# First feed-forward layer in groups of four tiles, with all score products added up by TensorE

## The chip, the cores and the metric

The kernel runs on one core of a Trainium2 chip. A time is the device time of one execution in microseconds (us); the time of a kernel is the median of several runs. TensorE multiplies matrices (PE in the profile, its weight loads PEld), VectorE (DVE) and ScalarE (ACT) work on elements, GpSimd (POOL) helps, SyncE (SP) issues transfers. Each engine takes its instructions in the order in which they were written and waits at semaphores.

## The reference, cut to what matters

Two transformer blocks over x of shape (2, 1024, 128), float32. The change lies in the feed-forward part of the first block, which works on each token by itself: 16 tiles of 128 tokens. In it the 16 heads of one token attend to each other:

```python
h = rmsnorm(x, gamma1)                                   # x: modulated layer norm of the residual
q = (h @ Wq + bq).reshape(b, t, 16, 8)
kv = ((h @ Wdown + bdown) @ Wup + bup).reshape(b, t, 16, 16)
k, v = split(kv, 2, axis=-1)
att = softmax(einsum('bthd,btgd->bthg', q, k) / sqrt(8))  # 16 x 16 scores per token
out = einsum('bthg,btgd->bthd', att, v).reshape(b, t, 128)
x = x + (out @ Wo + bo)
h2 = rmsnorm(x, gamma2)
gate = softmax(h2 @ Wg + bg)                              # 8 experts, dense
x = x + einsum('btd,edf,bte->btf', h2, We, gate)
```

The result, times a gate, is added to the residual; then comes the second block.

## The kernel before

Tokens lie on the 128 partitions, one tile of 128 tokens after another (`X`, `HX`, `XH`); `hT` holds the transposed tokens. PSUM has eight banks of 512 float32 per partition. The stage in question is `heads()`, one function per engine, each with its queue order written out by hand; layer 0's attention comes before, layer 1's projection after.

Most steps go by halves of eight tiles (one batch each). The halves pass: residual and layer-norm statistics (DVE `statistics`, eight `bn_stats` and six small operations), root and standardising on ACT (`root`, `standardise`), modulation (first half on DVE, second on POOL), squares and root (ACT), inverse root (DVE `root_inverse`), scaling (ACT `scaled`), transposition by PE into bank 0 (L589) and copying by ACT (`keep_turned`, L935), the latent product (L602), and per tile the projection `qkv` (L610 to L612: query, its bias, key and value) into banks 6 and 7, copied by ACT to `QF` (L943). PE does all eight projections of a half before it goes on.

Then the 16 tiles go by eight pairs. For pair p, DVE `scores(p)` multiplies query and key of each head pair, 2048 elements per tile. For the first tile (L1181) they are laid out in planes by d and PE adds the planes with eight identity products of 256 columns (`add_scores`, L619); for the second (L1186) DVE adds them itself (L1187). `shifted` takes off the maxima (L1193 to L1196), ACT takes the exponential (L948), DVE `values(p)` multiplies with the values (L1206) and sums the weights, PE `add_values` adds 16 planes (L627), DVE `normalised` divides (L1213). There is one buffer for the score products (`PROD` 0, 1) and one for the value products (`PROD` 2, 3): `scores(p)` waits until `add_scores(p - 1)` is through, `values(p)` for `add_values(p - 1)`.

By halves again: turning (`turn_out`), the output product with its bias (L643, L644, eight products of 128 columns a group), `second_input` (L1226), POOL's addition to `X` (L1576, L1577), squares, root, scaling, turning (`turn_h2`), gates (L657), their softmax, and per tile the product with the eight experts (`experts`, L669, two products of 512 columns). `mixed` (L1249) adds two tiles' experts, weighted, to `X`, 16 operations. Then the statistics for layer 1 by halves, standardising (L817), transposition (L466), and the first projection (L484). The same normalisation by halves stands at the start of the kernel and before the second feed-forward layer.

Of the kernel before, what the change touches and what calls it, by code (L numbers as in the profile page):

```python
# [14 lines left out]
P = 128  # L15
B, S, D = 2, 1024, 128
H, HD = 16, 8
# [3 lines left out]
HALF = T // 2  # L21
LN0, LNF, LN1, LNG = range(4)
U = B * PAIRS
# [21 lines left out]
POOL_INIT = 1  # L45
# [22 lines left out]
def build(nc, io, out):  # L68
    ctx = ExitStack()
    with ctx:  # L70
# [25 lines left out]
        EPS = sb("EPS", [P, 2])  # L96
        W3 = sb("W3", [P, 2, P])
# [21 lines left out]
        WUP = sb("WUP", [L + 1, 2 * D])  # L119
        LT = sb("LT", [L + 1, T * P])  # L120
        FB = sb("FB", [1, 2, P])
# [60 lines left out]
        XG = over.enter_context(nc.sbuf_tensor("XG", [P, TB, D], F32))  # L182
# [34 lines left out]
        for n in """ln_var ln_std ln_scale ln_xhat rows_final wog_ready weg_ready x_loaded_0 x_loaded_1 f_mod f_sq f_rms f_rrms f_h f_hT_psum f_hT_copied  # L217
            f_lat f_lat_copied f_qkv f_qkv_copied f_a f_acc_a f_sub f_exp f_c f_acc_c f_out f_oT f_oT_copied f_o f_x2 f_h2 f_h2T f_h2T_copied f_gate f_gexp_in f_gexp f_xg f_y f_y_used g_hT g_hT_copied g_high g_split g_lg g_tanh_in g_tanh g_cw
            g_cw_out g_cw_in_0 g_cw_in_1 g_up g_gelu g_lo g_y g_y_read g_acc g_cur g_last g_last_added g_fin g_step g_pstep""".split():
            s[n] = sem(n)  # L220
# [46 lines left out]

        slots, had = [], {}
        for t in range(T):
            bank = (6, 2)[t % 2] if t < 4 else (4, 6, 2)[(t - 4) % 3]  # L270
            slots.append((bank, had.get(bank)))
            had[bank] = t
# [56 lines left out]
        later(WUP[0:L, :], io["L0_ffn_Wup"])  # L329
        later(WUP[L:L + 1, :], row(io["L0_ffn_bup"]))  # L330
        later(FB[0:1, 0, :], row(io["L0_ffn_bq"]))
        later(FB[0:1, 1, :], row(io["L0_ffn_bo"]))
# [94 lines left out]
        def _(pe):  # L427
# [157 lines left out]
            def heads():  # L585

                def turn(g, full):
                    for t in range(GT * g, GT * g + GT):
                        last = tr(PS[:, 0, P * (t % GT):P * (t % GT) + P], XH[:, t, :], IDF)  # L589
                    last.then_inc(full, 1)  # L590

                def turn_h(b):
                    for g in (2 * b, 2 * b + 1):
                        pe.wait_ge(s["f_h"], g + 1)
                        pe.wait_ge(s["f_hT_copied"], g)
                        turn(g, s["f_hT_psum"])

                def latents(b):
                    for g in (2 * b, 2 * b + 1):
                        pe.wait_ge(s["f_hT_copied"], g + 1)  # L600
                        pe.wait_ge(s["f_lat_copied"], g)
                        mm(PS[0:L, 1, :], FW[:, 1, 0:L], hT[:, group(g)], start=True, stop=True).then_inc(s["f_lat"], 1)  # L602

                def qkv(b):
                    for t in range(TB * b, TB * b + TB):
                        pe.wait_ge(s["f_lat_copied"], t // GT + 1)
                        if t >= 2:
                            pe.wait_ge(s["f_qkv_copied"], t - 1)
                        bank = 6 + t % 2
                        mm(PS[:, bank, 0:P], hT[:, P * t:P * t + P], FW[:, 0, :], start=True, stop=False)  # L610
                        mm(PS[:, bank, 0:P], ONES[0:1, :], FB[0:1, 0, :], start=False, stop=True)
                        mm(PS[:, bank, P:3 * P], LT[:, P * t:P * t + P], WUP[:, :], start=True, stop=True).then_inc(s["f_qkv"], 1)  # L612
# [17 lines left out]
                def turn_out(b):  # L630
                    for g in (2 * b, 2 * b + 1):
                        pe.wait_ge(s["f_out"], 2 * g + 2)
                        pe.wait_ge(s["f_oT_copied"], g)
                        turn(g, s["f_oT"])

                def out_product(b):
                    for g in (2 * b, 2 * b + 1):
                        pe.wait_ge(s["f_oT_copied"], g + 1)
                        pe.wait_ge(s["f_x2"], g)
                        for t in range(GT):  # L640
                            o = PS[:, 1, P * t:P * t + P]
                            at = 512 * g + P * t
                            mm(o, hT[:, at:at + P], FW[:, 2, :], start=True, stop=False)  # L643
                            last = mm(o, ONES[0:1, :], FB[0:1, 1, :], start=False, stop=True)  # L644
                        last.then_inc(s["f_o"], 1)

                def turn_h2(b):
                    for g in (2 * b, 2 * b + 1):
                        pe.wait_ge(s["f_h2"], g + 1)
                        pe.wait_ge(s["f_h2T_copied"], g)  # L650
                        turn(g, s["f_h2T"])

                def gates(b):
                    pe.wait_ge(s["f_h2T_copied"], 2 * b + 2)
                    for t in range(TB):
                        at = S * b + P * t
# [3 lines left out]
                def experts(t):  # L660
                    bank, before = slots[t]
                    if t == 0:
                        pe.wait_ge(s["weg_ready"], 1)
                    if before is None:
                        pe.wait_ge(s["f_sub"] if bank == 2 else s["f_out"] if bank == 4 else s["f_qkv_copied"], (T if bank == 6 else TB))
                    else:
                        pe.wait_ge(s["f_y_used"], before + 2 - before % 2)
                    for hf in range(2):
                        last = mm(PS[:, bank + hf, :], hT[:, P * t:P * t + P],  # L669
# [4 lines left out]
                turn_h(0)  # L674
                latents(0)
                qkv(0)
                add_scores(0)
                turn_h(1)
                latents(1)
                qkv(1)  # L680
                add_scores(1)
                for p in range(4):
                    add_scores(p + 2)
                    add_values(p)
                add_scores(6)
                turn_out(0)
                out_product(0)
                add_values(4)
                add_scores(7)
                add_values(5)  # L690
                turn_h2(0)
                gates(0)
                add_values(6)
                experts(0)
                experts(1)
                add_values(7)
                experts(2)
                experts(3)
                turn_out(1)
                experts(4)  # L700
                experts(5)
                pe.wait_ge(s["f_gexp_in"], 1)
                out_product(1)
                experts(6)
                experts(7)
                turn_h2(1)
                gates(1)
# [966 lines left out]
```

## Time and profile before

| | |
|---|---|
| median of 3 runs | 1543.9 us (1542.57 to 1544.29) |
| profiled execution | 1538.83 us, its span 1537.1 us |
| PE busy | 1207.6 us (79%), mean granted clock 0.903 |
| DVE busy | 1116.7 us (73%) |
| ACT busy | 871.2 us (57%) |
| POOL busy | 246.7 us (16%) |
| chain that ended last | PE 54%, DVE 26%, issue 10%, ACT 7% |

A float32 product appears as two MATMUL instructions, so x16 of `add_scores` are eight products. The busy time of a group in a row runs to the end of its last instruction; the next group can start a little earlier. The granted clock is in parts of 2.4 GHz: 0.50 is 1.2 GHz.

### The profile page before, as it was taken

How to read it: one execution, taken by the hardware profiler on the slowest of the kernel's cores; microseconds unless marked ns; L12 is line 12 of the kernel's file. 1: busy time of each engine (PE TensorE's matmuls, PEld its weight loads, DVE VectorE, ACT ScalarE, POOL GpSimd, SP SyncE). 2: the span in 40 equal slices, each digit the busy share in tenths (PEclk: the TensorE clock that was granted, in tenths of full speed). 3: DMA queues.
4: the chain of work that ended last, by engine and by line, in shares of the span. 5: the costliest groups of instructions: out<-in, count | busy, mean ns of one | idle time of the engine just before them, and what ended most of it. 6: DMA issues, size and time to landing. Idle time of an engine off the chain costs nothing.

```text
span 1537.1 us, 20417 instructions
## 1 busy us (share of the span) xinstructions
PE 1207.6 (79%) x6858; PEld 645.4 (42%) x6858; DVE 1116.7 (73%) x2225; ACT 871.2 (57%) x1336; POOL 246.7 (16%) x305
## 2 busy tenths in 40 slices
PE   2658888884977796573777777777859999999998
PEld 2312222222656563230111111111348777787786
DVE  5777878743479654568888888887247777877786
ACT  2426666674310112250677777777447878778786
POOL 7220000001000101020000000000022233233322
PEclk9859999996679796885899999999859999999999
DMA  6011111100000000001000100100003111221111
GB/s 182 12 34 32 37 32 38 28 8 2 1 0 0 0 1 0 0 9 29 23 21 22 28 20 23 28 15 6 5 0 81 31 56 30 55 55 29 56 34 49
DMA packets 69410, 42.86 MB, mean 28 GB/s; under 512 B 49432, under 2 KB 58460, under 8 KB 67132
## 3 DMA queue, kind: packets, MB, share of 16 engines
q1 hardware_dynamic: 69308, 41.56, 11.1%
q8 instruction: 56, 0.92, 0.3%
q14 instruction: 46, 0.38, 0.2%
HBM read 23.76 MB, written 1.18 MB: 16 GB/s over the span
## 4 chain that ended last, share of the span: by engine, by line
PE 54%; DVE 26%; issue 10%; ACT 7%; SPq 1%; DMA 1%; POOL 1%; DVEq 0%; ACTq 0%; POOLq 0%
PE PS L550 13%; PE PS L516 10%; DVE NMA L1148 8%; PE PS L744 5%; PE PS L746 4%; PE PS L745 4%; PE PS L531 3%; ACT HMH L1018 2%; PE PS L627 2%; ACT XH L1015 2%; DVE PROD L1206 2%; DVE X L1249 2%; PE PS L669 2%; DVE HML L1438 2%; DVE PROD L1181 1%
## 5 line engine op out<-in xcount | busy, mean ns | idle before, releaser
L871 ACT ACTIVATE PB<-PS 128x1024 f32<-128x1024 f32 (+1 forms) x448 | 415.2, 932 | 179.9 <-PE PS L531 111.8
L516 PE MATMUL PS<-KT,QT 64*128 64x512 bf16 (+3 forms) x896 | 175.4, 382 | 171.9 <-DVE NMA L1148 115.0
L1148 DVE TENSOR_REDUCE NMA<-PS 128x1 f32<-128x512 f32 x384 | 247.4, 686 | 60.8 <-PE PS L516 58.2
L1438 DVE TENSOR_TENSOR HML<-XH,HMH 128x512 fp32r<-128x512 f32 x256 | 196.2, 780 | 79.4 <-ACT HMH L1018 72.0
L550 PE MATMUL PS<-PB,VA 128*32 128x512 f32 (+3 forms) x1792 | 253.1, 563 | 0.9 <-ACT PB L871 0.5
L516 PEld LDWEIGHTS PS<-KT,QT 64*128 64x128 bf16 x896 | 50.6, 93 | 425.5 <-DVE NMA L1148 198.6
L1015 ACT ACTIVATE XH<-PS,B 128x512 f32<-128x512 f32 x256 | 184.4, 720 | 27.4 <-PE PS L746 27.4
L1018 ACT ACTIVATE HMH<-PS,B 128x512 fp32r<-128x512 f32 x256 | 185.9, 726 | 0.0
L1148 DVE TENSOR_REDUCE NMB<-PS 128x1 f32<-128x512 f32 x256 | 164.9, 686 | 10.8 <-PE PS L516 10.6
L531 PE MATMUL PS<-QT,KT 64*128 64x512 bf16 (+3 forms) x896 | 164.8, 358 | 4.2 <-ACT PB L871 3.5
L1597 POOL TENSOR_TENSOR hT<-hT,HX 128x512 f32<-128x512 f32 x64 | 95.0, 1485 | 262.8 <-DVE HX L1447 262.7
L1145 DVE CUSTOM_DVE_ANT_0 HX<-PS,CAUSAL 128x128 f32<-128x128 f32 (+3 forms) x256 | 115.4, 488 | 26.0 <-PE PS L516 24.5
L744 PE MATMUL PS<-CTL,W1H 128*128 128x512 f32 x256 | 107.4, 420 | 9.4 <-ACT HMH L1018 9.3
L745 PE MATMUL PS<-CTH,W1L 128*128 128x512 f32 x256 | 101.2, 395 | 0.0
L746 PE MATMUL PS<-CTH,W1H 128*128 128x512 f32 x256 | 101.0, 394 | 0.0
L744 PE MATMUL PS<-HML,W2H 128*128 128x512 f32 x256 | 100.0, 391 | 0.1
L745 PE MATMUL PS<-HMH,W2L 128*128 128x512 f32 x256 | 99.7, 390 | 0.0
L746 PE MATMUL PS<-HMH,W2H 128*128 128x512 f32 x256 | 99.6, 389 | 0.0
L1563 POOL TENSOR_SCALAR NMP<-NM 128x16 bf16<-128x16 f32 x32 | 8.1, 252 | 569.0 <-DVE NM L1155 569.0
L627 PE MATMUL PS<-PROD,CST 128*128 128x256 f32 x256 | 67.6, 430 | 16.8 <-DVE PROD L1206 16.8
L550 PEld LDWEIGHTS PS<-PB,VA 128*32 128x32 f32 x1792 | 39.6, 108 | 84.4 <-ACT PB L871 56.2
L627 PEld LDWEIGHTS PS<-PROD,CST 128*128 128x128 f32 x256 | 55.4, 220 | 28.9 <-DVE PROD L1206 19.6
(233 smaller groups left out, 1644.6 us busy)
## 6 DMA issues: line engine op xcount, KB each, us to landing
CWB<-chosen SPq DMA_DIRECT2D x16, 1024.0 KB, 5.0
KT<-KP SPq DMA_DIRECT2D x192, 32.0 KB, 2.0
QT<-QP SPq DMA_DIRECT2D x192, 32.0 KB, 2.0
hT<-OT SPq DMA_DIRECT2D x64, 32.0 KB
X<-in_L_attn_x SPq DMA_DIRECT2D x2, 512.0 KB, 5.2
CSV<-in_rope SPq DMA_DIRECT2D x1, 1024.0 KB, 4.8
W<-in_L_ffn_W SPq DMA_DIRECT2D x1, 1024.0 KB, 6.6
W<-in_L_ffn_W SPq DMA_DIRECT2D x4, 256.0 KB, 7.2
```

Of the source, the lines that this page charges most:

```text
L516: mm(PS[:, banks[a], 0:w], QT[64 * a:64 * a + 64, r, P * i:P * i + P], KT[64 * a:64 * a + 64, r, 512 * c:512 * c + w], start=True, stop=Tr ...
L531: last = [mm(PS[:, 2 * (n % 2) + a, q0:512], KT[64 * a:64 * a + 64, r, P * j:P * j + P], QT[64 * a:64 * a + 64, r, 512 * half + q0:512 * h ...
L550: last = mm(PS[c0:c0 + 32, 6, q0:512], VA[:, v0:v0 + 32], PB[:, 2 * (j % 2) + half, a, q0:512], start=j == 0, stop=j == (3 if l == 0 and h ...
L627: last = mm(PS[:, 4 + p % 2, 0:256], IDF, PROD[:, 2:4, P * g:P * g + P], start=g == 0, stop=g == H - 1)
L744: mm(o, wh, xl, start=start, stop=False)
L745: mm(o, wl, xh, start=False, stop=False)
L746: return mm(o, wh, xh, start=False, stop=stop)
L871: A(PB[:, 2 * (j % 2) + half, :, q0:512], PS[:, 2 * (n % 2):2 * (n % 2) + 2, q0:512], ACT.Exp, scale=scale)\
L1015: A(HMF[:, f, :], PS[:, 2 + f, :], ACT.Gelu_apprx_tanh, bias=B1[:, e, f:f + 1])
L1018: A(HMH[:, k % (2 * FC), :], PS[:, 2 + f, :], ACT.Gelu_apprx_tanh, bias=B1[:, e, f:f + 1])\
L1148: V.tensor_reduce(dst[:, v % 2, a, i:i + 1], PS[:, bank, 0:w], AX.X, ALU.max).then_inc(s[f"mx_reduced{l}"], 1)
L1438: V.tensor_tensor(HML[:, at, :], HMF[:, f, :], HMH[:, at, :].bitcast(F32), ALU.subtract).then_inc(s["g_lo"], 1)
```

## The change

The whole stage goes by groups of four tiles: layer norm, its modulation (now all on DVE, with the standardising as one `tensor_scalar` per tile), squares, turning, latents, output product, second input, gates and the next statistics. The three other normalisations go by groups of four too, with the root of one group ahead of the standardising of the one before. Squares and root stay on ACT; before the second turn the tokens are no longer scaled, the inverse root is put into the gate logits and gate weights instead. ACT loads its function tables by a dummy operation ahead of where they are wanted.

POOL reorders the projection weights once (`WUX`, `WQX`, four copies in `gate_products`), so that query and key come out by d and head. The query bias joins the latents' bias row: a projection is two products, of 384 and 128 columns. Both tiles' score products lie in planes, and PE adds both with eight products of 512 columns; DVE adds none. `shifted` is one maximum and one subtraction of 512 elements. The bias of an output product is one product of 512 columns for four tiles. `experts(n)` now makes four experts of two tiles, `mixed(n)` adds them (8 operations). One bank, 0, serves all turns and bank 1 latents, output products and gates, in the orders of the lists `turns` and `shared`.

```diff
+        turns = [("h", 0), ("h", 1), ("h", 2), ("h", 3), ("o", 0), ("o", 1), ("n", 0), ("o", 2), ("n", 1), ("n", 2), ("o", 3), ("n", 3)]
...
+                def qkv(t):
...
+                    mm(PS[:, bank, 0:3 * P], LT[:, P * t:P * t + P], WUX[:, :], start=True, stop=False)
+                    mm(PS[:, bank, 0:P], hT[:, P * t:P * t + P], WQX[:, :], start=False, stop=True).then_inc(s["f_qkv"], 1)
...
                     for d in range(HD):
-                        last = mm(PS[:, 2 + p % 2, 0:256], IDF, PROD[:, 0, 256 * d:256 * d + 256], start=d == 0, stop=d == HD - 1)
+                        last = mm(PS[:, 2 + p % 2, :], IDF, PROD[:, 0:2, 256 * d:256 * d + 256], start=d == 0, stop=d == HD - 1)
...
+                def out_product(g):
+                    pe.wait_ge(s["f_turned"], turn_at["o", g] + 1)
+                    bank_one("o", g)
+                    mm(PS[:, 1, :], ONES[0:1, :], FB[0:1, :].unsqueeze(1).broadcast_to([1, GT, P]), start=True, stop=False)
+                    for t in range(GT):
+                        at = 512 * g + P * t
+                        last = mm(PS[:, 1, P * t:P * t + P], hT[:, at:at + P], FW[:, 2, :], start=False, stop=t == GT - 1)
+                    last.then_inc(s["f_o"], 1)
...
+                def modulated(g):
+                    four, b = slice(GT * g, GT * g + GT), GT * g // TB
+                    dve.wait_ge(s["ln_std"], G * LNF + g + 1)
+                    link(V.reciprocal(ST1[:, four], ST3[:, four]))
+                    for t in range(GT * g, GT * g + GT):
+                        last = V.tensor_scalar(XH[:, t, :], X[:, t, :], ST4[:, t:t + 1], ST1[:, t:t + 1], ALU.subtract, ALU.mult)
+                    link(last)
+                    link(V.tensor_tensor(HX[:, four, :], XH[:, four, :], group_row(b, 2), ALU.mult))
+                    V.tensor_tensor(HX[:, four, :], HX[:, four, :], group_row(b, 1), ALU.add).then_inc(s["f_mod"], 1)
...
+                        last = V.tensor_tensor(PROD[:, i, :].rearrange("p (d h g) -> p d h g", d=HD, h=H),
+                                               q.rearrange("p (d h) -> p d h", d=HD).unsqueeze(3).broadcast_to([P, HD, H, H]),
+                                               k.rearrange("p (d g) -> p d g", d=HD).unsqueeze(2).broadcast_to([P, HD, H, H]), ALU.mult)
+                    last.then_inc(s["f_a"], 1)
...
+                    raw = PS[:, 2 + p % 2, :].rearrange("p (x g) -> p x g", g=H)
+                    link(V.tensor_reduce(SMX[:, p % 2, :], raw, AX.X, ALU.max))
+                    V.tensor_tensor(SCR[:, p % 4, :, :, :].rearrange("p t h g -> p (t h) g"), raw, to3(SMX[:, p % 2, :], H), ALU.subtract)\
+                        .then_inc(s["f_sub"], 1)
```

The new queue orders, in short (a number is the group, pair, tile or half expert product):

```
PE:  turn h0, latents 0, qkv 0-3, add_scores 0, turn h1, latents 1, qkv 4 5, add_scores 1, qkv 6 7, add_values 0,
     add_scores 2, turn h2, latents 2, add_scores 3, qkv 8 9, add_values 1, qkv 10 11, add_scores 4, turn h3, latents 3,
     add_values 2, qkv 12 13, add_scores 5, qkv 14 15, turn o0, add_values 3, out_product 0, add_scores 6, add_values 4,
     add_scores 7, turn o1, turn n0, out_product 1, add_values 5, gates 0, experts 0, add_values 6, experts 1, turn o2,
     turn n1, out_product 2, experts 2, add_values 7, gates 1, experts 3, turn n2, turn o3, gates 2, out_product 3,
     experts 4 5, turn n3, experts 6, gates 3, experts 7-15
DVE: residual 0, statistics 0, residual 1, statistics 1, modulated 0, residual 2, statistics 2, modulated 1, inverse 0,
     residual 3, statistics 3, modulated 2, inverse 1, modulated 3, scores 0, inverse 2, scores 1, inverse 3, shifted 0,
     values 0, scores 2, shifted 1, (scores p+2, values p, shifted p+1, normalised p-1) for p = 1 to 3, scores 6,
     second_input 0, values 4, shifted 5, normalised 3, inverse, scores 7, values 5, shifted 6, second_input 1,
     normalised 4, values 6, gate_logits 0, shifted 7, ..., mixed 0, values 7, mixed 1, second_input 2, ..., mixed 15
ACT: root 0, root 1, squares 0, root 2, scaled 0, root 3, squares 1, keep_turned h0, scaled 1, keep_latents 0, keep_qkv 0 1,
     squares 2, keep_qkv 2 3, squares 3, keep_turned h1, keep_latents 1, exp 0, scaled 2, keep_qkv 4 5, exp 1, keep_qkv 6 7,
     keep_turned h2, scaled 3, keep_latents 2, keep_qkv 8 9, exp 2, keep_qkv 10 11, keep_turned h3, keep_latents 3, exp 3, ...
```

POOL multiplies and adds the second input to `X` by groups of four (it had halves).

## Rows read from the trace of the kernel before

**Rows 1.** Busy time by stretch: us, PE, PEld, DVE, ACT, POOL, PEclk, DMA, GB/s
```profile
388.50:440.00 51.50, 46.01 (x146) 33.66 (x146) 25.95 (x14) 17.26 (x47) 0.00 (x0) 0.70 0.00 1
440.00:515.00 75.00, 54.16 (x216) 44.75 (x215) 74.14 (x60) 4.23 (x7) 0.00 (x0) 0.86 0.00 0
515.00:572.20 57.20, 51.79 (x199) 41.11 (x200) 29.65 (x49) 10.54 (x32) 4.73 (x2) 0.82 0.00 1
572.20:648.00 75.80, 49.23 (x121) 25.09 (x120) 35.44 (x138) 15.36 (x42) 4.74 (x2) 0.77 0.00 0
```
**Rows 2.** Groups by line and shape, 356 to 657 us: busy us, mean ns | idle before
```profile
L1206 DVE TENSOR_TENSOR PROD<-SCR,QF 128x2048 f32<-128x2048 f32 x16 | 35.9, 2284 | 7.1 <-PE PS L627 7.0
...
L1249 DVE SCALAR_TENSOR_TENSOR X<-PS,GW,X 128x128 f32<-128x128 f32 x128 | 33.8, 342 | 26.3 <-PE PS L669 26.2
L1181 DVE TENSOR_TENSOR PROD<-QF 128x2048 f32<-128x2048 f32 x8 | 29.1, 3633 | 26.8 <-PE PS L619 14.5 <-ACT QF L943 12.3
...
L1187 DVE TENSOR_REDUCE SCR<-PROD 128x256 f32<-128x2048 f32 x8 | 18.3, 2286 | 0.3
L1186 DVE TENSOR_TENSOR PROD<-QF 128x2048 f32<-128x2048 f32 x8 | 18.3, 2283 | 0.0
```
**Rows 3.** Timeline of PE: start us, busy us, line, shape, count [idle before]
```profile
404.05 6.02 PE L619 MATMUL PS<-PROD,CST 128*128 128x256 f32 x16
...
415.68 0.70 PE L612 MATMUL PS<-WUP,LT 65*128 65x256 f32 x2
...
416.94 0.70 PE L612 MATMUL PS<-WUP,LT 65*128 65x256 f32 x2
...
444.66 9.73 PE L627 MATMUL PS<-PROD,CST 128*128 128x256 f32 x32 [3.64 <-DVE PROD L1206]
...
482.68 3.62 PE L619 MATMUL PS<-PROD,CST 128*128 128x256 f32 x16
...
538.18 7.17 PE L627 MATMUL PS<-PROD,CST 128*128 128x256 f32 x32 [1.46 <-DVE PROD L1206]
...
572.03 3.60 PE L669 MATMUL PS<-WEG,hT 128*128 128x512 f32 x8
```
**Rows 4.** Timelines of DVE, ACT and PE at the start of the stage
```profile
357.94 0.69 DVE L1078 TENSOR_TENSOR X<-X,PS 128x512 f32<-128x512 f32 x1 [0.94 <-PE PS L730]
...
359.56 1.65 DVE L1057 BATCH_NORM_STATS2 STAT<-X 128x6 f32<-128x128 f32 x8
...
361.97 1.28 DVE L1078 TENSOR_TENSOR X<-X,PS 128x512 f32<-128x512 f32 x2
...
376.44 2.45 ACT L928 ACTIVATE XH<-HX,RRM 128x128 f32<-128x128 f32 x8 [0.27 <-DVE RRM L1220]
378.94 0.69 ACT L935 ACTIVATE hT<-PS,FCOL 128x512 f32<-128x512 f32 x1
...
385.49 0.80 PE L610 MATMUL PS<-FW,hT 128*128 128x128 f32 x2
```
**Rows 5.** Timelines of DVE, ACT and PE at the end of the stage
```profile
648.02 1.64 DVE L1057 BATCH_NORM_STATS2 STAT<-X 128x6 f32<-128x128 f32 x8
...
651.32 3.18 ACT L817 ACTIVATE XH<-X,ST 128x128 f32<-128x128 f32 x8 [0.47 <-DVE ST L1071]
...
657.04 2.40 PE L484 MATMUL PS<-hT,W 128*128 128x512 f32 x4
```
**Rows 6.** Chain that ended last, before the second feed-forward layer: start us, us, what
```profile
1123.23 1.66 DVE STAT L1057 x8
1126.53 3.18 ACT XH L817 x8
```
**Rows 7.** Timeline of POOL after its weight products
```profile
92.28 0.25 POOL L1563 TENSOR_SCALAR NMP<-NM 128x16 bf16<-128x16 f32 x1 [8.74 <-DVE NM L1155]
```
**Rows 8.** Timelines of POOL and DVE in the second feed-forward layer
```profile
1212.82 1.29 POOL L1597 TENSOR_TENSOR hT<-hT,HX 128x512 f32<-128x512 f32 x1 [2.50 <-DVE HX L1447]
...
1212.91 1.28 DVE L1413 TENSOR_TENSOR CMP<-CMP,CEQ 128x64 f32<-128x64 f32 x1
```

More of the change, by code:

```diff
@@ L585, in heads @@
             def heads():
-                def turn(g, full):
-                    for t in range(GT * g, GT * g + GT):
[L589 to L602, printed above, removed]
@@ new lines, in experts @@
+                    bank, before = slots[n]
+                    if before is not None:
+                        pe.wait_ge(s["f_mix"], E0 * (before + 1))
+                    elif bank == 6:
+                        pe.wait_ge(s["f_qkv_copied"], T)
+                    else:
+                        pe.wait_ge(s["f_sub"] if bank == 2 else s["f_out"], T // 2)
+                    for i in range(2):
+                        t = 2 * k + i
+                        last = mm(PS[:, bank + i, :], hT[:, P * t:P * t + P],
@@ L911, in heads @@
             def heads():
-                def squares(n):
-                    b = n % B
-                    for t in range(HALF * b, HALF * b + HALF):
-                        last = A(XH[:, t, :], HX[:, t, :], ACT.Square, accum_out=SSQ[:, t:t + 1])
-                    last.then_inc(s["f_sq"], 1)
-                    act.wait_ge(s["f_sq"], n + 1)
-                def rms(n):
-                    half = slice(HALF * (n % B), HALF * (n % B) + HALF)
-                    A(RMS[:, half], SSQ[:, half], ACT.Sqrt, scale=1.0 / D, bias=EPS6).then_inc(s["f_rms"], 1)
@@ L924, in scaled @@
-                def scaled(n, out):
-                    b = n % B
-                    act.wait_ge(s["f_rrms"], n + 1)
-                    for t in range(HALF * b, HALF * b + HALF):
-                        last = A(XH[:, t, :], HX[:, t, :], ACT.Copy, scale=RRM[:, t:t + 1])
-                        if t % GT == GT - 1:
-                            last.then_inc(out, 1)
-                def keep_turned(b, full, copied, scale=1.0):
-                    for g in (2 * b, 2 * b + 1):
-                        act.wait_ge(full, g + 1)
-                        A(hT[:, group(g)], PS[:, 0, :], ACT.Copy, scale=scale).then_inc(copied, 1)
@@ new lines, in scaled, with tables, keep_turned @@
+                def scaled(g):
+                    act.wait_ge(s["f_rrms"], g + 1)
+                    for t in range(GT * g, GT * g + GT):
+                        last = A(XH[:, t, :], HX[:, t, :], ACT.Copy, scale=RRM[:, t:t + 1])
+                    last.then_inc(s["f_h"], 1)
+                def tables(func):
+                    alink(A(SCRAP[:, :], EPS[:, 0:1], func))
+                def keep_turned(what, g):
+                    n = turn_at[what, g]
+                    act.wait_ge(s["f_turn"], n + 1)
+                    scale = {"h": FCOL[:, 0:1], "o": 1.0, "n": FCOL[:, 1:2]}[what]
+                    A(hT[:, group(g)], PS[:, 0, :], ACT.Copy, scale=scale).then_inc(s["f_turned"], 1)
@@ L967, in heads @@
-                keep_turned(0, s["f_oT"], s["f_oT_copied"])
-                act.wait_ge(s["f_x2"], 2)
-                squares(B)
-                rms(B)
+                tables(ACT.Sqrt)
+                root(LNF, 0)
+                root(LNF, 1)
+                root_squares(0)
+                root(LNF, 2)
+                scaled(0)
+                root(LNF, 3)
+                root_squares(1)
+                keep_turned("h", 0)
+                scaled(1)
+                keep_latents(0)
```

597 lines of the change are left out of this document (350 added, 247 removed).

## Prediction, made before the changed kernel was run

> **What bounds the kernel now.** I read the page first. PE is busy 79% of the span and DVE 73%, so neither is the bound everywhere, and the chain that ended last changes hands between them. The change lies in one stage, the first feed-forward layer, so I cut that stage out with the table of busy time by stretch [rows 1]. Four parts differ. From 388.5 to 440 us PE is busy 46 of 51.5 us at a granted clock of 0.70: it projects all 16 tiles, eight at a time, while DVE waits (26 us busy). From 440 to 515 DVE is busy 74.1 of 75 us: here DVE bounds. From 515 to 572 PE has 52 of 57 us and DVE 30. From 572 to 648 PE has 49 and DVE 35 of 76 us, so both mostly wait for each other. Over these four parts DVE has 25.5 + 0.9 + 27.5 + 40.4 = 94 us with nothing to do, in a stage of 300; that is where a regrouping can gain.
>
> Then I read the groups by line and shape [rows 2]. In the DVE-bound part one pair of tiles costs DVE the products for PE (3.55 us from start to start), the products for itself (2.28), its own sums (2.29), the products with the values (2 x 2.24), and about 3.3 us of small work: the period is 15.5 us. The first product has the same 2048 elements as the second, yet takes 3.63 against 2.28 us; it reads one operand with a step of 16 elements, the second reads both along 8 neighbours. PE in that part needs 3.6 us for the score sums and 7.17 us for the value sums at full clock [rows 3].
>
> **The change part by part.** Per pair, DVE loses its 2.29 us of sums, and both products now read one operand held and one in neighbours, as the products with the values do at 2.24 us [rows 2]. I take 2 x 2.24 = 4.5 us for both (bounds 4.5, and 7.1 if both cost as the slow one). The shift works on 512 elements at once, two operations of about 0.69 us, as a 512-element addition from PSUM takes [rows 4], for four of half that size: no gain. DVE per pair: 4.5 + 1.4 + 5.5 + 0.35 = 11.8 us for 15.5.
>
> PE pays. The score sums are 8 products of 512 columns for 256. In instructions, 16 of 512 columns are as many columns as the 32 of 256 of the value sums: 7.17 us, +3.6 us per pair [rows 3]. A pair then costs PE 14.3 us, and with two projections and a share of turning about 17. So PE becomes the bound of the pair loop, and 30 us less of DVE is not the gain. The gain has to come from what the new order overlaps. I walk the stage by its queues, from 357.94 us on [rows 4].
>
> *Head.* The statistics of eight tiles took 2.41 us to the next operation, of four 1.6. DVE's queue to the second modulated group: three residuals of 0.72, three statistics, two modulations of about 2.7 (four scalings of some 0.2, two 512-element operations of 0.69, reciprocal and links), in all 12.4 us: 370.4. Then an inverse (0.2) and four scaled copies at 2.45/8 = 0.31: 372. ACT's queue has the fourth group's root and the second group's squares ahead of the copy of the turned tokens; they end at about 375.2. Copy 0.69, latent product at half clock 1.7, its copy 0.7: the first projection starts at 378.7, where it started at 385.49, 6.8 us earlier.
>
> *Pairs.* A projection is two products of 384 and 128 columns for three of 128, 128 and 256: the same 512 columns, one instruction pair less. A tile took 1.26 us at full clock, from 415.68 to 416.94 [rows 3]; I take 1.07 (bounds 0.86 by 512 columns alone, and 1.26) and 2.06 at half. Four at half end at 387; the first score sums then warm up, as those at 404.05 did (6.02 for 3.62 us): 7.17 + 2.4 = 9.6, to 396.6. From here to the end of the last value sums PE has 7 score sums (50.2), 8 value sums (57.4), 12 projections (12.8), three groups of turning and latents (4.2), five turns (2.3), three output products of 2.4 (one 512-column bias and four of 128, for eight of 128), one of gates (1.0) and three expert products at 3.60/2 less overlap, 1.73 (5.2): 140.3 us at full clock. Waits that stay open where PE has nothing to run: six for a copy by ACT between turning, latents and the next product (0.8 to 0.9 each, 5.2), 2.3 where the third score sums but one wait for DVE, 1.9 ahead of the seventh value sums: 9.4 us. End at 546.3; it was 572.2.
>
> *Rest.* From there DVE bounds: 13 mixings of 8 operations (8 x 33.8/128 = 2.12 us [rows 2]) 27.6, three statistics 5, gate work 6, the second input and a normalisation 1.1, scalings 1.2, waits 5.4 (gates, then the last output product ahead of the fifth expert product): 46.3 us, to 592.6. Before it was 76 us to 648 [rows 5], since eight tiles had to pass each step.
>
> *End.* Statistics of four 1.6, root and inverse 0.8, four standardised tiles 3.18/2, a copy 0.7, two turns of four tiles 2: 6.9 us to the first projection of layer 1, for 9.15 [rows 5]. That projection starts at 599.5 instead of 657.04: **-57.5 us**.
>
> *The other normalisations.* Before the second feed-forward layer, statistics and standardising of the last eight tiles stand on the chain [rows 6]; by four they give half: 0.8 + 1.6 = **-2.4 us**. The one at the start gets the small operations of two more groups on DVE, 2 x 0.8 us [rows 4], and hides two roots; I take 0 (bounds -1 and +1.6). GpSimd's four copies of weights lie ahead of its 8.74 us wait for the first maxima [rows 7], which hides them; without it they would cost about 2 us, by their size against the additions there.
>
> *Clock.* The sums above hold at full clock. The value sums at 444.66 took 9.73 for 7.17 us after 3.6 us in which PE had nothing [rows 3]: up to 2.5 us per dip. My walk has five stretches of over 4 us of light or no PE work ahead of sums: 5 x 2.4 = **+12 us** (bounds 0, and 50, if each of 8 sums dips and the 33 us of light products all run at half clock).
>
> *GpSimd.* Its two operations per half ran while DVE waited for the output product and its followers. Now they come as eight operations of 512 elements, some 1.3 us each [rows 8], in DVE's busiest stretch. A 64-element operation of DVE took 1.28 us beside GpSimd's 1.29 us one, so they can hold each other up. Bounds 0 and 8 x 1.29 = 10.3; two of four groups fall into waits of DVE, and of the others most is hidden where PE has sums ahead: **+2 us**. The Trainium skill, SBUF — State Buffer, section Who interferes with whom, says that a DVE instruction with two SBUF inputs contends with a GpSimd instruction that reads SBUF; by that rule the scores' and values' products are exposed and the mixings are not. The row agrees with it; charged in full it would make the sum 8.3 us worse.
>
> Sum: -57.5 - 2.4 + 12 + 2 = -46 us against the profiled execution's 1538.8 us (span 1537.1 and 1.7 around it): 1492.8. The median of the runs, 1543.9, lies 5.1 us above that execution; I carry this over: **1498 us**.
>
> **The rivals.**
> 1. *Full clock throughout.* The new loop leaves PE hardly a gap, and at 538.18 the value sums ran at 7.17 us after one of 1.5 us. Then the 12 us are not paid: 1486. Against it: the first eight projections ran at half clock for 17 us without a gap [rows 1].
> 2. *The hand-offs eat it.* ACT's queue is strict: copies of two projections stand behind an exponential that waits for DVE, and a score product waits for the sums before it, since there is one buffer for them. If every pair pays 4 us for that, 32 us: 1530. For it: DVE already shows 26 of 51.5 us busy where it depends on PE and ACT [rows 1]. Against it: the walk has such waits in it, and most have 4 to 8 us of PE work ahead.
> 3. *Slower.* One mechanism: the clock in the pair loop. PE alternates between sums and light products with small waits; if it stays at 1.2 GHz there, 140 us become 280 and the time 1498 - 12 + 140 = 1626. It is slower than before from the point where some 58 us of the 140, two fifths, run at half clock. For it: 0.70 between 388.5 and 440, where PE was busy nine tenths of the time [rows 1]. Against it: 0.86 between 440 and 515, and runs of sums were fast within 5 us. The Trainium skill, TensorE: Matmul & The Clock Gate, section A second HAM failure mode: psum-queue depth-cycling, tells of a kernel whose short waits between groups kept the clock going back and forth; by that rule this rival would be the likely one. The trace bears it out only in part, as dips after gaps of 2 to 5 us.
> 4. *The change does not relieve DVE.* If the new products cost 3.55 us each, DVE needs 14.4 us a pair, still less than PE's 17; 2.6 us show at about four of eight pairs: 1508.
>
> **How the numbers follow.** Forecast 0.68, rival 1 0.10, rival 2 0.11, rival 3 0.05, rival 4 0.06. The likeliest is 1498. Clock and GpSimd terms reach from -14 to +30 around it, and rivals 1, 2 and 4 fall at 1486, 1530 and 1508; the range 1476 to 1527 leaves out rival 3, most of rival 2 and the ends of the forecast. A difference of 0.2% (3 us) is what can be told from no change: faster 0.93, same 0.02, slower 0.05.
>
> **What would show it.** Right: the score sums at 7.2 us, DVE's score products at 2.24 us each, no sums of products on DVE; the last value sums end at 550 to 562, against 572; from there to the first projection of layer 1 about 53 us for 85; the clock between 400 and 550 at 0.85 or above; the rest of the kernel unchanged but for 2.4 us. Wrong: a clock near 0.6 in the pair loop, or a pair period above 20 us with PE idle, or score products at 3.6 us.

## The result and the profile after

The changed kernel takes **1478.97 us** (median of 4 runs, 1478.48 to 1480.79), the kernel before 1543.98 us on the same chip (4 runs, 1542.57 to 1544.29): a ratio of 0.958, 95% interval 0.957 to 0.960. Forecast were 1498 us, with a range from 1476 to 1527. The profiled execution took 1480.79 us (span 1479.0), 58.0 less than the one of before.

The stage cut by busy time, as in [rows 1]: head, loop over the pairs, rest, end; us, then PE, PEld, DVE, ACT, POOL, the granted clock, DMA share, GB/s.

```profile
360.51:380.52 20.01, 6.15 (x31) 3.75 (x30) 19.04 (x74) 8.05 (x32) 0.00 (x0) 0.67 0.00 0
380.52:545.30 164.78, 155.58 (x539) 98.48 (x539) 103.84 (x112) 39.72 (x103) 11.52 (x6) 0.94 0.00 1
545.30:593.50 48.20, 34.79 (x98) 16.24 (x97) 38.50 (x167) 12.66 (x32) 2.56 (x2) 0.89 0.00 0
593.50:601.20 7.70, 3.70 (x17) 3.33 (x17) 2.62 (x16) 5.31 (x12) 0.00 (x0) 0.50 0.01 2
```

The stage lasts from 360.51 to 601.20 us, 240.7 us for 299.1: 58.4 us less. Of these 7.5 lie in the head, 21.9 in the loop, 27.6 in the rest and 1.3 in the end (before: 27.6, 186.7, 75.8 and 9.0 us). In the loop PE is busy 94% of the time at a clock of 0.94, and DVE has 61 of 165 us with nothing to do. In the kernel before PE was busy as long there, 155.0 us from 385.49 to 572.20, at a clock of 0.80; what fell is the time in which it has nothing to run, from 31.7 us to 9.2. The groups of the stage that answer to [rows 2]:

```profile
L1310 DVE TENSOR_TENSOR PROD<-SCR,QF 128x2048 f32<-128x2048 f32 x16 | 37.0, 2355 | 17.3 <-PE PS L639 16.6 <-ACT SCR L990 0.7
L1291 DVE TENSOR_TENSOR PROD<-QF 128x2048 f32<-128x2048 f32 x16 | 35.9, 2286 | 26.9 <-PE PS L631 21.4 <-ACT QF L985 5.5
...
L1354 DVE SCALAR_TENSOR_TENSOR X<-PS,GW,X 128x128 f32<-128x128 f32 x128 | 34.3, 343 | 8.0 <-PE PS L674 7.9
```

All 16 score products now take 2.29 us (2.2 from start to start), where eight took 3.63, and no sums of products are left on DVE. The mixings (L1354) lost 18 us of their waits. On PE (start, busy us; compare [rows 3] and the last row of [rows 5]):

```profile
380.52 1.65 PE L623 MATMUL PS<-WUX,LT 65*128 65x384 f32 x2 [0.77 <-ACT LT L981]
...
387.70 8.99 PE L631 MATMUL PS<-PROD,CST 128*128 128x512 f32 x16
...
401.65 7.03 PE L631 MATMUL PS<-PROD,CST 128*128 128x512 f32 x16
...
410.26 7.07 PE L639 MATMUL PS<-PROD,CST 128*128 128x256 f32 x32
...
428.86 8.83 PE L631 MATMUL PS<-PROD,CST 128*128 128x512 f32 x16 [2.37 <-DVE PROD L1291]
...
520.36 8.86 PE L639 MATMUL PS<-PROD,CST 128*128 128x256 f32 x32 [2.05 <-DVE PROD L1310]
...
534.82 3.58 PE L674 MATMUL PS<-WEG,hT 128*128 128x512 f32 x4
...
601.20 2.83 PE L494 MATMUL PS<-hT,W 128*128 128x512 f32 x4
```

Score sums (L631) and value sums (L639) cost the same 7 us, 6.9 from start to start. Where PE waited 2 us for DVE the next sums take 8.8. The granted clock says why (columns as in the first table):

```profile
401.65:408.50 6.85, 6.85 (x18) 3.05 (x17) 6.09 (x5) 2.55 (x7) 0.00 (x0) 1.00 0.00 1
428.86:432.00 3.14, 3.14 (x4) 1.38 (x5) 3.14 (x2) 0.00 (x0) 0.00 (x0) 0.53 0.03 5
432.00:437.50 5.50, 5.50 (x13) 2.34 (x12) 3.87 (x6) 0.00 (x0) 0.00 (x0) 0.96 0.00 0
```

The sums at 401.65 run at 1.00, 2.4 GHz; those at 428.86 have 0.53 in their first 3.1 us, all but the first 0.2 us of it at 0.50, that is at 1.2 GHz, and end at full speed. In those at 520.36 the clock is 1.00 at the start and 0.50 from 521.2 to 524.3 us: it falls behind the wait, not in it. DVE's timeline shows the other side. Of the 16 pairs of large products nine wait for PE, and three for a copy or an exponential by ACT:

```profile
439.12 4.50 DVE L1291 TENSOR_TENSOR PROD<-QF 128x2048 f32<-128x2048 f32 x2 [3.15 <-ACT QF L985]
...
455.05 4.49 DVE L1291 TENSOR_TENSOR PROD<-QF 128x2048 f32<-128x2048 f32 x2 [1.35 <-PE PS L631]
464.44 4.49 DVE L1310 TENSOR_TENSOR PROD<-SCR,QF 128x2048 f32<-128x2048 f32 x2 [4.90 <-PE PS L639]
```

### The profile page after: what moved, and what is told of

Read it like the earlier page. It is cut to its first block, busy times and chain, and to the rows that moved or that the text cites. A ratio compares the mean times of both kernels' runs of the same rounds, so it can differ in the third digit from the quotient of the medians.

```text
span 1479.0 us, 20408 instructions
## 1 busy us (share of the span) xinstructions
PE 1192.4 (81%) x6802; PEld 613.5 (41%) x6802; DVE 1105.7 (75%) x2307; ACT 871.7 (59%) x1333; POOL 248.6 (17%) x312
## 4 chain that ended last, share of the span: by engine, by line
PE 66%; DVE 20%; issue 7%; ACT 4%; SPq 1%; DMA 1%; POOL 1%; DVEq 0%; ACTq 0%; POOLq 0%
PE PS L560 14%; PE PS L526 11%; DVE NMA L1244 8%; PE PS L777 7%; PE PS L779 7%; PE PS L778 7%; PE PS L631 4%; PE PS L639 4%; PE PS L541 3%; DVE X L1354 2%; PE PS L623 1%; PE PS L806 1%; ACT HMH L1107 1%; ACT XH L1104 1%; ACT PB L912 1%
## 5 line engine op out<-in xcount | busy, mean ns | idle before, releaser
L777 PEld LDWEIGHTS PS<-CTL,W1H 128*128 128x128 f32 x256 | 48.9, 191 | 32.2 <-ACT HMH L1107 24.2
L631 PE MATMUL PS<-PROD,CST 128*128 128x512 f32 x128 | 60.0, 624 | 2.4 <-DVE PROD L1291 2.4
```

Of the source, the lines that this page charges most:

```text
L631: last = mm(PS[:, 2 + p % 2, :], IDF, PROD[:, 0:2, 256 * d:256 * d + 256], start=d == 0, stop=d == HD - 1)
L777: mm(o, wh, xl, start=start, stop=False)
```

## The experiments

The change has two halves: the order by groups of four tiles, and the new sharing of the score products (PE adds up all, columns reordered). The first two runs have one half each. A ratio is to the kernel before, run on the same chip. "Stage" below is the time from the first residual after the attention to the first projection of layer 1 in a run's profile.

**The order by groups alone.** The changed kernel's order, with the scores as before: one tile of a pair is added up by PE, the other by DVE, columns in their natural order.

```
-  last = mm(PS[:, 2 + p % 2, :], IDF, PROD[:, 0:2, 256 * d:256 * d + 256], ...)
+  last = mm(PS[:, 2 + p % 2, 0:256], IDF, PROD[:, 0, 256 * d:256 * d + 256], ...)
...
+  link(V.tensor_tensor(product, a, c, ALU.mult))
+  link(V.tensor_reduce(SCR[:, p % 4, 1, :, :], product, AX.X, ALU.add))
```

> The changed kernel in its new order, by groups of four, but with the old arithmetic of the scores: weights not reordered, PE adds the first tile of a pair (256 columns), DVE multiplies the second and adds it itself, shift in four operations. Theory (the gain is the overlap that the groups give; PE bounds the new pair loop): PE loses 3.45 us a pair and DVE gets 3.7 back, so DVE with 15.5 us a pair becomes the bound instead of PE with about 17: 1472 us, between 1464 and 1482. Rival (the relief of DVE carries half of the gain): 8 x 3.7 = 30 us come back: about 1509 us.

Measured: 1470.25 us (1468.47 to 1470.67), ratio 0.953 (0.950 to 0.956). That is below the changed kernel, whose interval begins at 0.957. DVE, start and busy us:

```profile
450.49 3.65 DVE L1294 TENSOR_TENSOR PROD<-QF 128x2048 f32<-128x2048 f32 x1
454.06 2.28 DVE L1299 TENSOR_TENSOR PROD<-QF 128x2048 f32<-128x2048 f32 x1
456.38 2.29 DVE L1300 TENSOR_REDUCE SCR<-PROD 128x256 f32<-128x2048 f32 x1
458.70 4.49 DVE L1319 TENSOR_TENSOR PROD<-SCR,QF 128x2048 f32<-128x2048 f32 x2
...
466.00 3.65 DVE L1294 TENSOR_TENSOR PROD<-QF 128x2048 f32<-128x2048 f32 x1
```

A pair takes 15.5 us here and DVE has no gap; in the changed kernel it takes 18.0 (447.91 to 465.91 us on PE). From the first projection to the last value sums it is 154.3 us for 164.8, and the stage is 230.2 us for 240.7: the 10 us lie in the loop and nowhere else. The whole gain of the change, and more, comes without the new arithmetic, which costs some 9 us of it.

This run keeps the smaller parts of the change as well: projections of two products, one bias product for four tiles, no scaling before the second turn, function tables loaded ahead. No run takes these away, so their share is not shown. By the steps at 2.4 GHz the first two are about 11 us of PE's time, an estimate (16 projections of 0.87 us for 1.26, four output products of 2.05 for 3.3), in a stage that is 69 us shorter.

**The new arithmetic alone**, in the order of before by halves.

```
-  last = mm(PS[:, 2 + p % 2, 0:256], IDF, PROD[:, 0, 256 * d:256 * d + 256], ...)
+  last = mm(PS[:, 2 + p % 2, :], IDF, PROD[:, 0:2, 256 * d:256 * d + 256], ...)
...
+  Q.tensor_copy(WUX[:, 0:P].rearrange("p (d h) -> p h d", h=H), up[:, :, 0:HD])
```

> The kernel before in its old order, by halves, with the new arithmetic alone: weights reordered once, both products of a pair in planes, PE adds both with products of 512 columns, shift in two operations. Theory: in the five pairs that DVE bounded, PE with 14.3 us takes over from DVE with 15.5 (-6 us); the first three and the last score sums lie on the path and cost 3.6 us more each at full clock, more at half (+14 or more): 1550 us, between 1542 and 1558. Rival (relief of DVE): 30 us less, 1514 us; for a gain of a third of that, 1534.

Measured: 1540.82 us, ratio 0.9998 (0.998 to 1.002): no difference, neither the loss that I expected nor a gain. PE's sums show why:

```profile
406.59 9.33 PE L622 MATMUL PS<-PROD,CST 128*128 128x512 f32 x16
433.09 9.73 PE L622 MATMUL PS<-PROD,CST 128*128 128x512 f32 x16
447.48 9.45 PE L622 MATMUL PS<-PROD,CST 128*128 128x512 f32 x16 [4.66 <-DVE PROD L1182]
...
463.67 7.03 PE L622 MATMUL PS<-PROD,CST 128*128 128x512 f32 x16
...
477.45 7.03 PE L622 MATMUL PS<-PROD,CST 128*128 128x512 f32 x16
```

In the old order the eight projections stand ahead of the pairs, so PE has nothing but sums there: 13.8 us a pair (463.67 to 477.45), less than DVE's 15.5. That saves 1.7 us a pair. But the first three sums, 9.3 to 9.7 us each, stand on the path and begin at 1.2 GHz (a clock of 0.50 in their first 3.4 us): from the stage's start to the end of the third it is 96.6 us for 83.1 in the kernel before, to the end of the seventh 151.7 for 145.4. This is made good only behind the pairs. There the kernel before has PE wait for a copy, which stands in ACT's queue behind an exponential that waits for DVE:

```profile
510.49 1.09 PE L589 MATMUL PS<-CST,XH 128*128 128x128 f32 x4 [6.76 <-ACT hT L935]
```

Here this wait is 1.29 us, and the last value sums end at 211.1 us for 214.3. The stage is 295.8 us for 299.1 in the two profiles, a difference that one profile each can't show (see the dips in the next section). With the order by groups the projections go between the sums, PE has 18 us a pair, and the same edit turns into a loss. The two halves don't add up: 0 alone, +9 together.

**DVE's products made longer again** in the changed kernel; this is my fourth rival, made true.

```
-  q, k = QF[:, t, 0:P], QF[:, t, P:2 * P]
+  q, kv = QF[:, t, 0:P], QF[:, t, P:3 * P]
...
+  c = kv.rearrange("p (g e) -> p e g", g=H)[:, 0:HD, :].unsqueeze(2).broadcast_to([P, HD, H, H])
```

> The changed kernel with the new order of the weights' columns undone: both tiles' products of a pair are formed from the natural layout, as the one product was before (3.55 us each, 2.24 in the changed kernel); PE still adds up both. That puts 16 x 1.3 = 21 us more on DVE in the pair loop, and is also the fourth rival of the prediction without its condition. Theory, PE is the bound of the changed kernel's pair loop and DVE has 61 of 165 us idle there: the longer products disappear in DVE's waits, apart from the first pair's 2.6 us and the two or three places where PE waited for DVE (2 to 2.5 us each, with a slower stretch of TensorE's clock behind them): 1480 to 1487 us, 1483. Rival, the pair loop is a chain through both engines, so that DVE's time counts whoever is busier: 1478 + 21 = 1499, by the prediction's own rival 10 us above the changed kernel or more.

Measured: 1490.45 us, ratio 0.965 (0.963 to 0.967): 11.5 us above the changed kernel by the medians, 10 by the ratios, for 21 us of work on DVE, midway between the two theories. PE's score sums:

```profile
390.12 9.24 PE L631 MATMUL PS<-PROD,CST 128*128 128x512 f32 x16 [2.66 <-DVE PROD L1293]
406.66 8.83 PE L631 MATMUL PS<-PROD,CST 128*128 128x512 f32 x16 [2.17 <-DVE PROD L1293]
...
438.30 9.04 PE L631 MATMUL PS<-PROD,CST 128*128 128x512 f32 x16 [5.01 <-DVE PROD L1293]
...
457.56 7.03 PE L631 MATMUL PS<-PROD,CST 128*128 128x512 f32 x16
...
475.56 7.03 PE L631 MATMUL PS<-PROD,CST 128*128 128x512 f32 x16
...
509.99 8.83 PE L631 MATMUL PS<-PROD,CST 128*128 128x512 f32 x16 [2.39 <-DVE PROD L1293]
```

From the stage's start to the end of the fourth score sums it is 87.1 us, in the changed kernel 77.2; to the end of the last value sums 195.7 and 184.8. So 9.9 of the 10.9 us arise at the first four pairs, where the queue fills and PE waits for the products of three, with a stretch at 1.2 GHz in the sums behind the wait. From the fifth pair to the seventh a pair takes 18.0 to 18.1 us in both, and the longer products vanish in DVE's waits. At the eighth PE waits once more (2.39 us, and 8.83 for the sums); that this does not show in the total is because two later dips of the changed kernel are missing here (value sums at 534.37, 7.17 us for 8.86; expert products at 547.14, 1.88 for 3.58). PE bounds the loop only where it is full.

**Shared sums with reordered columns.** If PE and DVE share the score sums, do the contiguous products still help?

```
+  link(V.tensor_reduce(SCR[:, p % 4, 1, :, :].rearrange("p h g -> p (h g)"),
+                       PROD[:, 1, :].rearrange("p (d x) -> p x d", d=HD), AX.X, ALU.add))
```

> The changed kernel (order by groups, columns reordered, contiguous products) with the sharing of the sums as in the kernel before: PE adds up one tile of a pair (256 columns), DVE adds up the other with one reduction that reads the planes. Per pair PE falls from 18.3 to about 14.7 us, DVE rises to 2 x 2.24 + 2.29 + 4.7 + 0.7 + 2.5 = 14.2 us, against 15.5 with the natural layout. Theory, the slower of the two engines sets the pace and both are now level: 14.7 to 15.2 us a pair, some 5 us in all below the order by groups alone (1470.3): 1461 to 1469 us, 1465. Rival, a reduction that reads 16 planes 1 KB apart costs more than one that reads neighbours (2.29 us): at double the time DVE is at 16.5 us a pair, and the time is 1474 to 1480, no better than the changed kernel.

Measured: 1470.71 us, ratio 0.952 (0.950 to 0.954): the same as the order alone, short of my 1465. DVE (start, busy us):

```profile
451.87 4.48 DVE L1291 TENSOR_TENSOR PROD<-QF 128x2048 f32<-128x2048 f32 x2
456.38 3.70 DVE L1298 TENSOR_REDUCE SCR<-PROD 128x256 f32<-128x2048 f32 x1
```

The reduction through the eight planes 1 KB apart takes 3.7 us where the one over neighbours took 2.29. That is the rival's mechanism at 1.6 times instead of double: the 1.35 us saved in the first product come back in the reduction, and DVE is at 15.55 us a pair as before. PE needs 14.6, but waits twice, and the sums behind each wait are long:

```profile
433.57 9.64 PE L639 MATMUL PS<-PROD,CST 128*128 128x256 f32 x32 [4.98 <-DVE PROD L1317]
...
481.84 8.86 PE L639 MATMUL PS<-PROD,CST 128*128 128x256 f32 x32 [4.17 <-DVE PROD L1317]
```

**Both tiles to PE for two pairs of eight**, the fourth and the seventh, behind whose scores those value products stand.

```
+  FULL = (3, 6)
...
+  both = p in FULL
+  last = mm(PS[:, 2 + p % 2, 0:512 if both else 256], IDF, PROD[:, 0:2 if both else 1, 256 * d:256 * d + 256], ...)
```

> The kernel with shared sums and reordered columns (1470.7 us), where for two of the eight pairs, the fourth and the seventh, PE adds up both tiles as in the changed kernel. In the kernel with shared sums PE waited 4.98 and 4.17 us for the value products of the second and the fifth pair, which stand on DVE behind the scores of the fourth and the seventh; each wait was followed by value sums at a lower clock (9.64 and 8.86 us for 7.07). Per such pair DVE gives up 4 to 4.5 us and PE takes 3.4. Theory, DVE sets the pace there (15.5 us a pair against PE's 14.7) and PE has 9 us of waits to fill: 2 to 3 us for each of the two pairs, 1464 to 1468 us, 1466. Rival, the change's own choice is right wherever PE would wait and its longer sums only stand where the wait was: 1470 to 1472, no gain.

Measured: 1464.96 us (1463.07 to 1465.46), ratio 0.951 (0.949 to 0.953). The interval still overlaps that of shared sums, so the gain of 2 to 6 us (by the ratios and by the medians) rests on the trace as well. The stage is 222.1 us for 229.2, and PE reads

```profile
423.33 8.73 PE L633 MATMUL PS<-PROD,CST 128*128 128x512 f32 x16 [2.37 <-DVE PROD L1293]
...
433.64 7.07 PE L641 MATMUL PS<-PROD,CST 128*128 128x256 f32 x32
...
471.55 7.03 PE L633 MATMUL PS<-PROD,CST 128*128 128x512 f32 x16
478.42 7.07 PE L641 MATMUL PS<-PROD,CST 128*128 128x256 f32 x32
...
505.41 7.17 PE L641 MATMUL PS<-PROD,CST 128*128 128x256 f32 x32 [2.05 <-DVE PROD L1325]
```

The value sums at 433.64 and 478.42, which took 9.64 and 8.86 us above, start without a wait and at 2.4 GHz. At the fourth pair the wait moved to the score sums (2.37 us, 8.73 long); at the seventh it is gone. This accounts for 2.6 us: the fifth value sums end 126.8 us after the stage's start, for 129.4. The other 4.5 us of the stage lie behind, where PE's operations are the same in both kernels: the value sums behind a wait of 2.05 us take 7.17 us for 8.86, and four expert products (at 518.17) 1.88 for 3.37. The last run below shows the same there, so it may follow from the change, but why is not shown.

**Products that nobody reads, to have TensorE at 2.4 GHz at the stage's start**, in the changed kernel, with shared sums, and with the two pairs given to PE:

```
+  for n in range(8):
+      mm(PS[:, 3, :], IDF, CST[:, 0:512], start=True, stop=True)
   turn("h", 0)
+  for n in range(2):
+      mm(PS[:, 3, :], IDF, CST[:, 0:512], start=True, stop=True)
```

> The changed kernel with ten identity products of 512 columns that nobody reads on PE in its idle time at the start of the stage, eight ahead of the first turn and two behind it. Theory (the granted clock sets the time of the first projections and score sums): they run at full clock, latents -0.9 us, two projections -1.7, the first score sums 8.99 to about 7: 4 to 5 us less, 1474 us. Rival (the first part is set by ACT's and DVE's queues, PE's clock there is hidden): within 1 us, 1478 to 1480 us; or slower by up to 2 us if the products delay the first turn.

> The kernel of the run with shared sums and reordered columns, with eight products of 512 columns that nobody reads ahead of the stage's first transposes and two behind them, so that TensorE is at 2.4 GHz for the stage's first projections. In the changed kernel these gave 1 to 1.6 us of a stage, since the first score sums then waited 2.46 us for DVE and ran at the lower clock again. Theory, the wait is for DVE's first products and not for the clock, and it stays: 0 to 2 us below the kernel without them, about 1464. Rival, with PE waiting for one product (2.24 us) and not for two, the clock holds through the first score sums too: 3 to 5 us below, about 1461.

> The same, with eight products that nobody reads ahead of the stage's first transposes and two behind them, as tried before (3 us in the kernel with shared sums, 1 to 2 in the changed kernel). Theory, the two gains add up, since one lies ahead of the first pair and the other at the fourth and the seventh: 1461 to 1465 us. Rival, the time gained ahead of the first pair is lost again where PE next waits for DVE: the same as without the products, 1466.

Measured: 1477.25 us (ratio 0.958, 0.955 to 0.961), 1467.61 (0.950, 0.948 to 0.952) and **1461.89** (1461.01 to 1462.87; 0.949, 0.947 to 0.951). In the changed kernel it can't be told from no change, where I had expected 4 to 5 us. The first four projections fall from 7.2 us together to 3.8, but PE then waits for both products, and the sums fall to 1.2 GHz all the same, 1.2 us after their start:

```profile
385.30 8.83 PE L631 MATMUL PS<-PROD,CST 128*128 128x512 f32 x16 [2.46 <-DVE PROD L1295]
```

With shared sums PE needs only the first product, waits 0.26 us, and takes 3.72 us for these sums; the rival had that right. But the next two projections and the second score sums then run slow instead (5.50 us for 3.62), so that 1.1 us is left behind these sums. The gains of some 3 us each in time are about as large as the intervals, and those in the stage, 2.0 us (227.2 for 229.2) and 3.1 (219.0 for 222.1), are of the size that one profile can't show; so neither is shown to come of the products. The last kernel is the fastest of the study, 17 us below the changed one by the medians and 15 by the ratios, with an interval well apart from its.

**The small operation at the kernel's start**; explained in the next section. In the changed kernel the halving of the means is written as another form of instruction:

```
-  V.tensor_scalar(ST4[:, four], ST4[:, four], 0.5, None, ALU.mult)
+  V.scalar_tensor_tensor(ST4[:, four], ST4[:, four], -0.5, ST4[:, four], ALU.mult, ALU.add)
```

> The changed kernel, but in the layer-norm statistics the halving of the mean is written as x - 0.5 x in one operation with two inputs, where a tensor_scalar with one input stood. Theory: the four statistics at the start wait 1.0 + 2.2 + 1.8 + 1.9 us at that tensor_scalar for GpSimd's fills, and that makes the stage start 2.6 us later than before; with the other operation they don't wait, the chain to the first modulation rows is 2 to 4 us shorter: 1475 to 1477 us. Rival (the start is later because four groups have more operations, or by the clock of PE there): no change, 1479 us, and the waits appear at the other operation or later.

Measured: 1478.22 us, ratio 0.958 (0.955 to 0.961): no measurable gain.

## Why the prediction was right, and where its sizes were off

**The mechanism held.** The gain is the overlap of projections, sums, mixings and the passage to the next layer, PE becomes the bound of the loop, and 30 us less of DVE is not the gain: the runs with one half each show it (ratios 0.953 for the order, 1.000 for the arithmetic). The last I had put down as "not the gain"; that the new sharing is a loss of 9 us I did not see, since I never priced the other sharing in the new order. By my own terms it was there to be had: 15.5 us of DVE against 17 of PE a pair.

**The stage**, by the walk's steps. The forecast with the terms for clock and GpSimd was 255.6 us (299.1 - 57.5 + 14); measured 240.7.
- *Head:* 20.0 us to the first projection, 20.8 forecast.
- *Pairs:* 164.8 us, 179.6 forecast (167.6 and 12 for the clock). This term was mis-sized, in two places. PE's operations are shorter: sums 6.9 us from start to start and not 7.17 (15 of them, 4.3 us), projections 0.87 and not 1.07 (12, 2.4 us; the bound by 512 columns alone was the right one), three output products 2.05 and not 2.4 (1.1): 7.8 us. For the sums I took busy times, which overlap by some 0.2 us, for steps. And the clock: behind the first score sums, which were priced apart, the loop has three stretches at 1.2 GHz, in the sums at 428.86 and 520.36 and in the expert products at 534.82, each 1.7 to 1.8 us too long: 5.3 us for the 12 that five stretches of 2.4 would have cost. That makes 14.5 of the 14.8 us; what is left in smaller terms nearly cancels.
- *Rest:* 48.2 us, 46.3 and 2 for GpSimd forecast. *End:* 7.7 for 6.9.

Not all of these dips are set by the code at the place: the changed kernel and the one with the other halving run the same code here, and at the same place the latter shows

```profile
533.69 1.88 PE L674 MATMUL PS<-WEG,hT 128*128 128x512 f32 x4
```

for 3.58 us, with a stage of 237.5 us for 240.7. What decides on such a dip no run shows. So I claim no difference of 2 or 3 us from one profile.

**The other normalisations:** -2.4 us forecast. Before the second feed-forward layer the statistics did halve, but the scaled copies did not:

```profile
1069.00 3.18 ACT L857 ACTIVATE XH<-X,ST 128x128 f32<-128x128 f32 x8
1072.09 1.89 ACT L1091 ACTIVATE W1H<-W 128x2048 fp32r<-128x2048 f32 x1
```

The third group's four stand behind the fourth group's root in ACT's queue, so still eight are in a row after it, as in [rows 6]. From the last residual to the weights' copy it is 5.8 us for 7.2 before: -1.4.

**The start of the kernel** I had at 0. The stage begins at 360.51 us, 2.6 later than in [rows 4]. One part is the change's. DVE's and POOL's timelines:

```profile
9.07 2.17 DVE L1151 TENSOR_SCALAR ST<-ST 128x4 f32<-128x4 f32 x1
...
12.90 1.82 DVE L1151 TENSOR_SCALAR ST<-ST 128x4 f32<-128x4 f32 x1
```
```profile
7.71 3.50 POOL L1650 MEMSET KT<- 32x4096 bf16 x1
11.17 3.52 POOL L1651 MEMSET QT<- 32x4096 bf16 x1
```

A TensorScalar on four elements, 0.17 us elsewhere, lasts until GpSimd's fill ends (9.07 + 2.17 = 11.24), four times over. The Trainium skill, SBUF — State Buffer, section Who interferes with whom, has the rule: TensorScalar can run in a mode that takes the port pair that DVE shares with GpSimd, and whoever comes second is blocked for the whole instruction. With the other form of instruction the four waits are gone (0.16 us each), which agrees. But the time hardly moved: there DVE met the same fills a little later, 3.44 us at

```profile
22.18 3.44 DVE L1458 TENSOR_SCALAR SC<-SC 128x4 f32<-128x4 f32 x1
```

and DVE's last operation of that part starts at 30.48 us for 31.88, and 30.51 before. So 1.4 us at most are the change's. The other part is not: products right behind take 1.96 us in before's profile and 3.73 in the changed kernel's, but 1.96 again in that of the run with unread products, whose start is the changed kernel's own; in the seven other runs with the changed kernel's start the stage begins between 358.73 and 361.71 us.

**The GpSimd term:** 2 us forecast. One pair of value products took 5.56 us for 4.49 beside GpSimd's operations:

```profile
484.81 5.56 DVE L1310 TENSOR_TENSOR PROD<-SCR,QF 128x2048 f32<-128x2048 f32 x2
```
```profile
484.98 3.24 POOL L1713 TENSOR_TENSOR XG<-HX,MODR 128x512 f32<-128x512 f32 x1 [152.74 <-DVE HX L1324]
```

One more held DVE for 0.9 us, the others fell into waits: 1.9 us in all. GpSimd's own operation took 3.24 us for 1.27.

**From the profile to the median.** I carried over the 5.1 us by which the median of before lies above its profiled execution. The changed kernel's median lies 1.8 us below its own. With this the miss of 19 us is 12 in the sum (14.9 in the stage, less the start and the normalisation) and 7 in the step from profile to median.

**The range.** 1479 lies inside it by 3 us, and partly by luck. By the prediction's own terms the reach below 1498 was 14 us, that is 1484; no term stands behind the 8 us from there to 1476. Its reach above does not follow either: the bounds given, 50 for the clock and 10.3 for GpSimd, make +46 and not +30. Of the signs named, the last value sums came too early, at 545.3 us and not at 550 to 562, though the stage began late; the score sums, the products and the clock came as named, and from there to the next layer it was 55.9 us for about 53. Three figures were read wrongly, and none moves the sum: the small work in a pair of the old loop is 2.9 us and not 3.3, the first eight projections ran at half clock for 18.6 us and not 17, and the end took 9.0 us from the row given and not 9.15.

**The rivals.** Full clock throughout (1486) was nearest in time, but not for its reason: the clock did dip, for 5.3 us. That hand-offs eat the gain is refuted by PE's gaps in the loop, 9.2 us in all where the walk had 9.4; that the loop stays at 1.2 GHz, by its clock of 0.94. The fourth, tried as such, cost 10 to 11.5 us where I had worked out 10, and as I had worked it out: PE's waits grew at four of the eight pairs (the first, second, fourth and eighth), by 2.2 to 2.7 us each.

## What to carry to other kernels

Of a change with two halves, price each half in the other's new surroundings: here moving adds from DVE to PE was worth nothing in the old order and cost 9 us in the new one, because the new order had already put PE's projections between the sums. When two engines are nearly level, give the extra work to the one that would wait, pair by pair (2 of 8 here), and not to one for all; and walk the first pairs apart from the steady loop, for a wait there can be paid twice, once as a wait and once as sums that run partly at 1.2 GHz (8.83 us for 7.03 behind a wait of 2.37; not always, 7.17 behind one of 2.05). For the length of a step take start to start, not busy time.

## What was not expected of the hardware

- A reduction over elements 1 KB apart takes 3.7 us for 2048 elements, over neighbours 2.29; a product with one operand at a step of 16 elements takes 3.63 for 2.28. A reordering moves this cost from one operation to the other.
- Who pays where GpSimd and DVE meet differs. Beside the value products GpSimd paid more, 3.24 us for 1.27 against 5.56 for 4.49 on DVE; at 562.03 a product of four elements on DVE took 1.03 us for 0.16, while GpSimd's operation kept its 1.27.
- The clock can fall when TensorE is at work again. Behind waits of 2.0 to 2.5 us sums began at a granted clock near 1.00 and fell to 0.50 some 0.2 to 1.4 us later (at 428.86 and 520.36 in the changed kernel, at 406.66 in the one with longer products, at 385.30 in the first with unread products); behind a wait of 5 us they began at 0.50 (433.57 with shared sums).
- Filling TensorE with unread products helped only until its next wait for DVE in the changed kernel: 3.4 us gained on four projections, 1.6 left at the first score sums behind them (34.5 us after the stage's start for 36.0), nothing measurable at the end.
